# Sixteen groups of f16 products of constants in TensorE's prologue

## What was changed

A step `warm` is new on TensorE: it waits for a semaphore of another engine and then issues `n` products of 128 rows by 512 columns in f16. Their operands are constants read as f16 (`ones_b`, `less_mean`). Fourteen groups write a bank of `ps_T` that nobody reads in the prologue; the last two write the bank that `G.0` overwrites, and wait for `prepared()` and for that bank first. Sixteen such steps are put into `PE_FIRST`; all other steps keep their order. TensorE also waits for `ones_ready` at its start.

```diff
--- before.py
+++ after.py
@@ -35,9 +35,10 @@
 
 
 PE_FIRST = steps("""
-    rank_T.0 o_T.0 ssm_T.0 lin.0 l0_proj.0 l0_proj.1 qk_v.0 big_T.0 big_all.0 wo_T.0 u_T.0 pr_scales.0 u_fast.0
-    l0_out.0 l0_out.1 pr_T.0 l0_out.2 l0_out.3 u_bound.0 fc_T.0 f0_out.0 f0_out.1 f0_out.2 f0_out.3 pr_T.1 fc_T.1
-    G.0 G.1 V.0 V.1
+    warm.0 rank_T.0 o_T.0 ssm_T.0 lin.0 warm.1 l0_proj.0 warm.2 l0_proj.1 qk_v.0 warm.3 warm.4 warm.5 warm.6 warm.7
+    warm.8 big_T.0 warm.9 big_all.0 wo_T.0 u_T.0 pr_scales.0 warm.10 warm.11 u_fast.0 warm.12 l0_out.0 l0_out.1
+    pr_T.0 l0_out.2 l0_out.3 u_bound.0 warm.13 fc_T.0 f0_out.0 f0_out.1 f0_out.2 f0_out.3 pr_T.1 fc_T.1 warm.14
+    warm.15 G.0 G.1 V.0 V.1
 """)
 PE_STEPS = steps("""
     scores.0 scores.1 scores.2 scores.3 scores.4 pv.0 l0_proj.0 l0_proj.1 scores.5 pv.1 scores.6 wo.0 pv.2 scores.7
@@ -645,6 +646,22 @@
                         for k in range(KD):
                             last = pe.matmul(bank[:, 0, t * D + k * P:t * D + (k + 1) * P], prb[:, k, :],
                                              ident[:, :], start=True, stop=True)
+                if step == "warm":
+
+                    event, count, n, into = WARM[j]
+                    if event is not None:
+                        pe.wait_ge(event, count)
+                    if into == "T":
+                        bank = ps_T[:, 1, :]
+                    elif into[0] == "G":
+                        prepared()
+                        S_wait(0, into)
+                        bank = S_bank(into)[:, 0, :]
+                    else:
+                        bank = prep_bank(into)[:, 0, :]
+                    for _ in range(n):
+                        pe.matmul(bank, idle_w, idle_x, start=True, stop=True)
+                    return
                 if step == "big_T":
 
                     pe.wait_ge(big_ready, 5)
@@ -663,6 +680,27 @@
 
                 for s in PREP:
                     pe.wait_ge(prep_ev[s], 1)
+
+            idle_w = ones_b[:, 0:P // 2].bitcast(F16)
+            idle_x = less_mean[:, 0:2 * P].bitcast(F16)
+            WARM = (
+                (None, 0, 12, "T"),
+                (x_lo["l0"], 3, 4, "T"),
+                (x_lo["l0"], 4, 4, "T"),
+                (pre_abs, 1, 4, "T"),
+                (pre_exp, 1, 4, "T"),
+                (pre_log, 1, 4, "T"),
+                (delta_ready, 1, 4, "T"),
+                (cum_ready, 1, 5, "T"),
+                (ct_ready, 1, 4, "T"),
+                (num_ready, 1, 4, "T"),
+                (s_ready, 1, 4, "T"),
+                (w_ready, 1, 4, "T"),
+                (xs_ready, 1, 2, "T"),
+                (rstd_ready["l0y"], 4, 4, "T"),
+                (x_lo["a"], 3, 6, ("G", 0)),
+                (x_lo["a"], 4, 7, ("G", 0)),
+            )
 
             def product(dst, terms):
 
@@ -792,6 +830,7 @@
 
             pe.wait_ge(ident_ready, 1)
             pe.wait_ge(spread_ready, 1)
+            pe.wait_ge(ones_ready, 1)
             run_batches(pe, B, PE_FIRST, PE_STEPS, PE_LAST, prepare, run)
```

## What the kernel has to compute

```python
x = x + _layernorm(_L0_attn_ref(_layernorm(x), ...))   # state space: cumprod and cumsum over 1024 steps
x = x + _layernorm(_L0_ffn_ref(_layernorm(x), ...))    # x @ W.T + b + (x @ V_r) @ C.T
x = x + _layernorm(_L1_attn_ref(_layernorm(x), ...))   # softmax(Q K / 4) V, output product
x = x + _layernorm(_L1_ffn_ref(_layernorm(x), ...))    # ternary weights: w_fc plus a low rank term, relu^2, w_proj
```

## Baseline

| | before |
|---|---|
| median of 3 runs | 553.31 us (552.88 to 554.96) |
| the profiled execution, its span | 552.75 us, 550.7 us |
| TensorE matmul busy | 481.3 us (87%) |
| ScalarE, VectorE, GpSimd busy | 392.6, 370.0, 204.0 us |
| chain that ended last | TensorE 45%, ScalarE 25%, VectorE 12% |
| mean granted TensorE clock | 0.944 |

### Its profile

The page is one execution under the profiler, slowest core; times in us unless marked ns, Lnnn a source line. Parts: engine busy times, 40 slices in busy tenths (PEclk is TensorE's granted clock), DMA queues, the critical chain, the costliest instruction groups (busy, mean ns, idle before and its releaser), DMA issues.

```text
span 550.7 us, 8938 instructions
## 1 busy us (share of the span) xinstructions
PE 481.3 (87%) x3015; PEld 317.1 (58%) x3015; DVE 370.0 (67%) x745; ACT 392.6 (71%) x873; POOL 204.0 (37%) x286
## 2 busy tenths in 40 slices
PE   0727997989999999889899999898899999998993
PEld 0414665535676566546775586456765774776472
DVE  7489727297976476797963685979756766473362
ACT  2363837267789994578799965777999946574963
POOL 6164413060134455521242655601445460011336
PEclk9976667899989999999989999999999999999997
DMA  7700214127464314484463033584542133566002
GB/s 213 186 28 0 40 38 89 64 46 147 78 128 66 76 20 58 154 150 93 75 121 76 19 76 115 118 150 76 104 84 42 38 77 92 99 115 97 19 2 77
DMA packets 142854, 46.10 MB, mean 84 GB/s; under 512 B 137042, under 2 KB 139492, under 8 KB 142820
## 3 DMA queue, kind: packets, MB, share of 16 engines
q1 hardware_dynamic: 142820, 45.71, 39.9%
HBM read 7.95 MB, written 4.19 MB: 22 GB/s over the span
## 4 chain that ended last, share of the span: by engine, by line
PE 45%; ACT 25%; DVE 12%; issue 8%; DMA 6%; SPq 1%; POOL 1%; ACTq 0%; POOLq 0%; DVEq 0%
PE ps_S L670 17%; PE ps_T L670 17%; ACT xn_f L877 6%; ACT pr L984 4%; DVE nmax L1288 3%; ACT r L994 3%; ACT xn_b L877 2%; DMA xT_f<-xn_f 2%; PE ps_F L670 2%; DVE xn_f L1223 2%; PE ps_F L714 2%; PE ps_S L630 2%; ACT xn_f L889 2%; PE ps_S L629 2%; DVE st_l L1191 2%
## 5 line engine op out<-in xcount | busy, mean ns | idle before, releaser
L670 PE MATMUL ps_S<-xT_a,gT 128*128 128x512 f16 x384 | 87.3, 379 | 7.2 <-ACT pr L953 7.1
L670 PE MATMUL ps_T<-vv,pT 128*128 128x256 f16 x768 | 88.0, 273 | 5.2 <-DVE xb L1207 4.3
L670 PE MATMUL ps_S<-xT_b,w_fc 128*128 128x512 f16 x384 | 85.6, 379 | 0.4 <-ACT pr L984 0.2
L670 PEld LDWEIGHTS ps_T<-vv,pT 128*128 128x128 f16 x768 | 74.8, 98 | 18.5 <-DVE xb L1207 7.2
L670 PEld LDWEIGHTS ps_S<-xT_a,gT 128*128 128x128 f16 x384 | 36.0, 98 | 53.7 <-ACT pr L953 13.7
L670 PEld LDWEIGHTS ps_S<-xT_b,w_fc 128*128 128x128 f16 x384 | 37.1, 98 | 44.1 <-ACT pr L984 2.6
L670 PE MATMUL ps_T<-t_pr,r 128*128 128x256 f16 x512 | 57.1, 273 | 1.8 <-DVE xn_b L1314 1.8
L953 ACT ACTIVATE pr<-ps_S,nmax,c_qk 128x1024 f32<-128x1024 f32 x32 | 38.4, 1201 | 24.7 <-DVE nmax L1291 19.1
L670 PEld LDWEIGHTS ps_T<-t_pr,r 128*128 128x128 f16 x512 | 49.8, 98 | 9.2 <-DVE r L1308 2.6
L1308 DVE TENSOR_TENSOR r<-pr,r 128x1024 f16<-128x1024 f32 x24 | 31.6, 1330 | 28.4 <-ACT r L994 28.4
L1284 DVE TENSOR_TENSOR ph<-pr,ph 128x1024 f16<-128x1024 f32 x32 | 38.8, 1213 | 10.3 <-ACT ph L960 10.3
(11 more groups left out here) (219 smaller groups left out, 993.4 us busy)
## 6 DMA issues: line engine op xcount, KB each, us to landing
xin<-in_L_attn_x SPq DMA_DIRECT2D x8, 512.0 KB, 4.4
out<-xb SPq DMA_DIRECT2D x16, 256.0 KB, 2.3
r<-in_L_ffn_w_proj SPq DMA_DIRECT2D x1, 1024.0 KB, 7.5
r<-in_L_ffn_w_fc SPq DMA_DIRECT2D x1, 1024.0 KB, 6.2
xT_f<-xn_f SPq DMA_TRANSPOSE x32, 3.2
pT<-ph SPq DMA_TRANSPOSE x32, 4.3
xb<-in_L_attn_wo SPq DMA_DIRECT2D x1, 256.0 KB, 4.9
ph<-in_L_ffn_W SPq DMA_DIRECT2D x1, 256.0 KB, 6.5
```

Of the source, the lines that this page charges most:

```text
L670: last = pe.matmul(dst, lhsT, rhs, start=(n == 0), stop=(n == len(terms) - 1))
```

## A guess before measuring

The prediction took one prologue chain through TensorE, from 43.6 us to the first `G` and mostly at the lower clock, as the bound. Its terms, -1 + 2 - 2.5 + 2.7 and about 0.8, gave +2 us: 555.3 us, range 551 to 558.5.

## On the chip

Slower: a run takes 0.66% more time than it did.

| | before | after |
|---|---|---|
| median of 7 runs | 552.88 us (552.52 to 554.96) | 556.9 us (555.59 to 559.52) |
| ratio, 95% interval | 1 | 1.0066 [1.0039, 1.0092] |
| span of the profiled execution | 550.7 us | 554.0 us |
| TensorE matmul busy | 481.3 us | 498.6 us |
| mean granted TensorE clock | 0.944 | 0.950 |

By the ratio the kernel became slower by 0.66%, 3.6 us; the two medians are 4.0 us apart. TensorE's mean clock rose a little, and the time went up all the same.

What follows compares the result with a forecast made beforehand.

Steps and rivals of the forecast that it cites:

- The first groups: Prologue gaps that end with another engine's result: they cost nothing and gain an estimated 1 us up to `fc_T.0`.
- warm.13: Ahead of `fc_T.0`: its wait for the fourth row scale of `l0y` and four products make that step about 2 us later.
- fc_T.0: Prologue, sixteen pairs of products of transposed `w_fc`: could win 5.0 us from the higher clock; half counted, 2.5 us.
- The last two groups: Ahead of the first `G`: thirteen products on the path, likely 4.2 us, `G` then faster; net 2.7 us lost.
- warm.9: Prologue, ahead of `big_all`: a cost of about 0.8 us.

## Looking back

### Why the prediction came close, and which step of it failed

The forecast was 555.3 us, slower by 2 us; measured were 556.9 us, slower by 0.66%, 3.6 us.

The main cause is the place of the last three groups. They stand where TensorE's own order sets the end: four products between `u_bound` and `fc_T.0`, and thirteen between the last split of `w_fc` and the first `G`. With these three taken out and the other thirteen kept, the loss falls from 0.66% [0.39, 0.92] to 0.14% [-0.07, 0.34], so 2.9 of the 3.6 us are theirs. Twice the products ahead of `G` made the kernel another 3.4 us slower.

Step by step:

- The first groups were to cost nothing and to gain 1 us up to `fc_T.0`. They keep the clock at 1.00 from 35 to 40 us, where it was 0.54, and it is lost in the 3.91 us of idle time behind `big_T`, as forecast. Later it is 1.00 again, from 49 to 58 us, and the first two `l0_out` take 1.77 us less; but TensorE then waits 1.57 us for VectorE's `xin`, and the other two `l0_out` take 0.94 us more at the lower clock. So the gain did not arrive: counted from VectorE's reciprocal of `pre`, `u_bound` began 0.65 us later than before. Alone, the first groups took 0.8 us, with an interval that holds zero. `u_bound` ran at the lower clock, 3.78 us, in every profile with them, and so it did in one of three profiles without them.
- `warm.13` was to make `fc_T.0` 2 us later, by its wait and its products. Without it `fc_T.0` began 1.6 us earlier in the trace, and the kernel was 1.0 us faster, though the intervals of the two overlap. The amount is near; in the change all of it is the products, since the row scale had come 64.29 us into the span and `u_bound` ended behind that. The wait is real all the same: with empty groups, in a profile in which `u_bound` ran at the higher clock, TensorE stood idle for it for 2.08 us. The forecast's 2 us were worked out with everything 1 us earlier, and its sum then took that 1 us off once more; counted once, its terms give +3 us.
- `fc_T.0` was to win half of 5 us, 2.5 us, from the higher clock. This is the step that failed. From 66 to 78 us the granted clock is 0.50, with TensorE busy 12.00 of 12 us, and from its start to that of `f0_out.0` `fc_T.0` takes 11.41 us against 11.58 before. The clock was low when `u_bound` began, the four products ahead of `fc_T.0` ran at the lower clock, 1.89 us, and did not raise it; with or without them its pairs take 0.79 to 0.80 us, but for the first one behind them, 0.63 us. The size counted was not the error: `fc_T.1`, the same work begun at 1.00, took 8.29 us before and 8.58 us in the change, though it falls to 0.50 on the way. What was missing is that anything gave `fc_T.0` the higher clock at its start. The trace before had told that a busy engine is not enough: TensorE was busy without a pause from 52 us on, and the clock fell from 1.00 to 0.50 in `u_bound`, between 62 and 63 us.
- The last two groups were to cost 4.2 us and give `G` 1.5 us back, 2.7 net. In the trace thirteen products took 4.31 us, `G` 5.34 instead of 6.82 us, and the first transpose of the softmax came 2.2 us later than without them. In the times they took 1.6 us beside all other groups, 1.9 us beside the first thirteen, and 0.8 us by themselves. The mechanism was right, the size too high.
- `warm.9` was to cost 0.8 us ahead of `big_all`. `big_all` came 1.4 us later counted from the reciprocal of `pre` (5.77 against 4.39 us), and by the first `l0_out` 0.5 us were left.

That the sum came near is in part luck. By the times the first thirteen groups cost 0.8 us where -1 + 0.8 = -0.2 was forecast, `warm.13` 1.0 us where 2 - 2.5 = -0.5 was forecast, and the last two groups 1.6 us where 2.7 was. Two terms were too low and one too high: 2.0 us forecast, 0.8 + 1.0 + 1.6 = 3.4 us by parts, 3.6 us measured. Each of these parts is uncertain by more than 1 us.

One thing was not forecast: the waits alone, without any product, cost 0.50% [0.31, 0.70], 2.8 us. The 2.08 us ahead of `fc_T.0` is one half; the other is ahead of `G`, where TensorE passes the same waits three times, and 2.45 us instead of 0.66 lie between the split and `G`. So in these traces wait and products of a group are not added: the longer of them counts.

### What to carry to other kernels

Work that is only to hold the clock must end before the step behind it could start; read for each place what ended the idle time there. A group behind the wait that ends last costs its whole time, less what the step behind it wins from the clock: here 4.31 us against 1.48 us. Ahead of that wait it may cost less, which was not tried for these two groups. Read from the trace after the change whether the work that is to profit begins at the higher clock at all: here it did not, although TensorE was busy right ahead of it. Read also what the next step waits for: a faster stretch that ends in a wait for another engine gains nothing. And run the waits without the products: that shows what the order alone costs.

### What the runs showed of the hardware

- A busy TensorE does not always get the higher clock. The pairs of `fc_T`, f32 products of 128 rows in turn with products of 16 rows, ran 11.4 to 11.6 us without a gap in `fc_T.0` at 0.50, in all eight profiles. The same work in `fc_T.1` began at 1.00 in all eight and fell to 0.50 in its course, without a gap. `G` of the change, f16 products of 128 rows, ran at 1.00 throughout.
- The moment of a change of the clock differs between executions of the same steps: `u_bound` took 2.29 us in the profile of the kernel before and 3.78 us in that of the kernel with only the last two groups added, which stand behind it, and the next step began 2.5 us later. A single pair of traces can't tell a difference of that size here; that takes repeated times. The Trainium skill (TensorE: Matmul & The Clock Gate, Part 1, the HAM clock gate) says that the gate's observation runs on freely and does not begin anew with a kernel, so that the place of the change varies from run to run; the two profiles agree that the place varies, 2.29 and 3.78 us.
- Waits that are already fulfilled seem to cost TensorE time when nothing covers them: with some thirty more of them, 2.45 instead of 0.66 us passed ahead of `G`, and 1.79 us more for thirty make an estimate of 0.06 us each. Behind issued products they took none that shows.
- The granted clock that is shown for the first microseconds can mislead. The windows of the kernel after show 1.00 from the start to 8 us, but the twelve products of `warm.0` in its timeline

```profile
3.00 4.80 PE L663 MATMUL ps_T<-less_mean,ones_b 128*128 128x512 f16 x12 [3.00 <-DVE ones_row L1048]
```

  took 0.40 us each on average, where one takes 0.22 us at the higher clock (5.34 us for 24) and 0.47 us at the lower (1.89 us for four): most of them ran at the lower one. They also end 5.54 us before `rank_T` begins.
